# Moving the final norm of one half of the images out of the gated scan, to run stage by stage with that of the other half

**Profile.** One profiled execution on the slowest core, in us unless ns is written; L12 is line 12 of the kernel. 1 busy time (PEld: TensorE's weight loads), 2 busy tenths in 40 slices (PEclk: granted clock), 3 DMA queues, 4 the chain that ended last, 5 costly groups with the idle time before them and its releaser, 6 DMA issues.

```text
span 985.4 us, 20394 instructions
## 1 busy us (share of the span) xinstructions
PE 796.8 (81%) x7978; PEld 535.5 (54%) x7980; DVE 794.4 (81%) x2001; ACT 574.2 (58%) x859; POOL 244.6 (25%) x272
## 2 busy tenths in 40 slices
PE   3799999999999999999999979798667655543544
PEld 1577877877777777777777764483111111121222
DVE  8788889988888998888999965744459998989842
ACT  2277777677777777777766663214667636555002
POOL 6122222222222222222222211571201221124100
PEclk8699999999999999999999998799768765565656
DMA  8200000000000000002000000100005666556300
GB/s 225 65 1 3 1 2 2 2 1 3 1 2 2 2 2 1 3 1 103 1 3 2 1 2 4 46 1 0 2 0 97 129 128 126 95 100 128 80 0 17
DMA packets 11621, 34.13 MB, mean 35 GB/s; under 512 B 1879, under 2 KB 4359, under 8 KB 11271
## 3 DMA queue, kind: packets, MB, share of 16 engines
q0 software_dynamic: 5904, 21.24, 11.4%
q1 hardware_dynamic: 5623, 11.60, 4.0%
HBM read 10.81 MB, written 0.79 MB: 12 GB/s over the span
## 4 chain that ended last, share of the span: by engine, by line
PE 62%; DVE 22%; issue 5%; ACT 5%; POOL 2%; DMA 2%; POOLq 0%; SPq 0%; DVEq 0%; ACTq 0%
PE narrow L1453 5%; PE wide L1376 4%; PE scores_a L1425 4%; PE scores_b L1425 4%; PE last L1530 4%; PE scores_a L1412 3%; PE scores_b L1436 3%; PE scores_b L1412 3%; PE scores_a L1436 3%; PE narrow L1483 3%; DVE prod L991 3%; DVE prod L999 2%; PE last L1526 2%; PE wide L1516 2%; PE last L1503 2%
## 5 line engine op out<-in xcount | busy, mean ns | idle before, releaser
L376 POOL TENSOR_TENSOR stb<-stb,neg_half 128x4 f32<-128x4 f32 x48 | 48.4, 1007 | 253.2 <-DVE stb L679 253.2
L1104 ACT ACTIVATE d<-d 128x768 f32<-128x768 f32 x96 | 80.6, 839 | 18.4 <-DVE d L626 17.9
L1453 PEld LDWEIGHTS narrow<-v,pt 128*64 128x64 f32 x2304 | 78.7, 137 | 13.4 <-issue 13.4
L1453 PE MATMUL narrow<-v,pt 128*64 128x54 f32 x2304 | 84.9, 224 | 0.1
L371 POOL TENSOR_TENSOR sta<-sta,neg_half 128x4 f32<-128x4 f32 x48 | 48.9, 1018 | 104.8 <-DVE sta L566 104.8
L1111 ACT ACTIVATE pt<-scores_a 128x768 f32<-128x768 f32 x48 | 38.9, 810 | 56.6 <-PE scores_a L1436 56.6
L1120 ACT ACT_TABLE_LOAD x47 | 60.3, 1283 | 0.8
L1104 ACT ACT_TABLE_LOAD x46 | 59.0, 1283 | 0.8
L613 DVE TENSOR_REDUCE mx<-scores_a 128x12 f32<-128x768 f32 x48 | 46.0, 958 | 16.7 <-PE scores_a L1425 16.7
L1700 PE MATMUL scores_b<-xb,gates_w 128*32 128x512 bf16 x192 | 25.7, 543 | 40.4 <-DVE yo L1013 31.7
L1120 ACT ACTIVATE ga<-wide 128x512 f32<-128x512 f32 x48 | 28.7, 598 | 48.2 <-PE wide L1516 48.2
(11 more groups left out here) (330 smaller groups left out, 2168.2 us busy)
## 6 DMA issues: line engine op xcount, KB each, us to landing
gsum<-mag POOLq DMA_DIRECT2D x14, 512.0 KB, 4.6
ysum<-yo POOLq DMA_DIRECT2D x7, 768.0 KB, 5.8
ysum<-xd POOLq DMA_DIRECT2D x6, 768.0 KB, 5.8
gsum<-mag POOLq DMA_DIRECT2D x14, 256.0 KB, 4.7
wts<-in_wpack SPq DMA_DIRECT2D x6, 442.0 KB, 7.6
sed_w<-in_sed_in SPq DMA_DIRECT2D x1, 2304.0 KB, 8.0
graw<-in_gates_in SPq DMA_DIRECT2D x1, 1152.0 KB, 5.1
x_all<-in_x_tok SPq DMA_DIRECT2D x8, 96.0 KB, 2.9
```

Of the source, the lines that this page charges most:

```text
L1104: act.activation(d, d, ACT.Exp).then_inc(p_ready[u], 1)
L1453: op = pe.matmul(y_ps[64 * b:64 * b + 64, q * VO:(q + 1) * VO], t.pt[:, q, h, 64 * b:64 * b + 64], t.v[:, q, b, h * VO:(h + 1) * VO], star ...
```

**Old kernel.**

| what | value |
|---|---|
| time, median of 3 runs | 988.06 us (987.23 to 990.0) |
| the profiled execution: its own time | 987.27 us |
| the profiled execution: span of its instructions | 985.4 us |
| busy: TensorE / VectorE / ScalarE / GpSimd | 81% / 81% / 58% / 25% |
| mean granted TensorE clock, share of full speed | 0.865 |
| granted clock in the last five fortieths of the span, tenths | 6 5 6 5 6 |
| VectorE's last product of unit 7 ends, the adds that finish half 1 begin | at 944.5 us |
| tail of half 1: TensorE's first product begins | at 945.25 us |
| tail of half 1: ScalarE's scaling, squares and sums (L1311, L1317) | 965.00 to 969.7 us |
| tail of half 1: the last product is taken from PSUM by ScalarE | 981.71 to 982.3 us |

**Reference program.**

```python
def layernorm2d(x, w, b, eps=1e-05):
    mu = x.mean(axis=1, keepdims=True)
    var = ((x - mu) ** 2).mean(axis=1, keepdims=True)
    return (x - mu) / jnp.sqrt(var + eps) * w[None, :, None, None] + b[None, :, None, None]

def grn(x, gamma, beta, eps=1e-06):
    Gx = jnp.sqrt(jnp.sum(x * x, axis=(2, 3), keepdims=True))
    Nx = Gx / (Gx.mean(axis=1, keepdims=True) + eps)
    return gamma[None, :, None, None] * (x * Nx) + beta[None, :, None, None] + x

    ...
    out = gate_scan(xs, Ls, Gl, Gm, Gr, CHUNK)
    out = out * Us + xs * Ds
    out_y = out.reshape(B, 4, Din, H, W)
    y = jnp.einsum('bdchw,d->bchw', out_y, w_m)
    y = layernorm2d(y, ln_w, ln_b)
    y = grn(y, grn_gamma, grn_beta)
    return conv1x1(y, W_out)
```

**Patch.** Both tails at the end, stage by stage.

The calls of `tail(0, ...)` leave units 5, 6 and 7 on every engine. Behind unit 7, each engine runs each stage for half 0 and then for half 1. So that the two can be under way together, half 1 gets its own small tiles, its own tile for the normed values (over a gate tile that is no longer in use), its own PSUM banks (0 and 1) and its own semaphores. The arithmetic is the same.

```diff
+TAIL_BANK = (6, 0)
...
-        tvar = sb("tvar", [128, 2, 16])
-        rT = sb("rT", [16, 128])
-        gx = sb("gx", [128, 6, 8])
+        tvars = [sb(f"tvar{i}", [128, 2, 16]) for i in range(2)]
+        rTs = [sb(f"rT{i}", [16, 128]) for i in range(2)]
+        gxs = [sb(f"gx{i}", [128, 6, 8]) for i in range(2)]
...
+        yqs = [yq, gate[0][:, 0, :]]
...
@@ gpsimd
-                if u == 5:
-                    tail_rstd(0)
-                if u == 6:
-                    tail_norms(0)
...
-            tail_rstd(1)
-            tail_norms(1)
+            for hb in range(2):
+                tail_rstd(hb)
+            for hb in range(2):
+                tail_norms(hb)
@@ vector
-                if u == 6:
-                    tail(0, (2,))
...
-                if u in (5, 6):
-                    tail(0, (0,) if u == 5 else (3,))
...
-                if u in (5, 6):
-                    tail(0, (1,) if u == 5 else (4,))
...
-            tail(1, range(5))
+            for stage in range(5):
+                tail(0, (stage,))
+                tail(1, (stage,))
@@ scalar
-                if u in (6, 7):
-                    tail(0, (u - 6,))
                 first_guess(u)
-            tail(0, (2,))
-            tail(1, (0, 1, 2))
+            for stage in range(3):
+                tail(0, (stage,))
+                tail(1, (stage,))
@@ tensor
                     if hb == 0:
                         pe.wait_ge(y_added, Y_ADDED[3])
                     else:
-                        pe.wait_ge(out_ready, 2)
+                        for k in range(2):
+                            pe.wait_ge(gate_taken[k], (24, 21, 21)[k])
...
-                if u >= 5:
-                    tail(0, ((0,), (3,), (5,))[u - 5])
                 if u < 7 and u != 3:
                     gates(u + 1, (1, 2))
-                if u in (5, 6):
-                    tail(0, (1,) if u == 5 else (4,))
...
-                if u == 5:
-                    tail(0, (2,))
-            tail(1, range(6))
+            for stage in range(6):
+                tail(0, (stage,))
+                tail(1, (stage,))
```

More of the change, by code:

```diff
@@ L61 @@
 M_MEAN, M_VAR, M_RT, M_SPREAD, M_GM, M_OUT, M_ALL = (int(n) for n in np.cumsum([0, 1, 1, 1, 1, 1, 2]))
+A_YQ, A_NORM, A_SUM, A_OUT = 0, 3, 6, 12
 D_YC, D_VAR, D_RT, D_YN, D_V2, D_ALL = (int(n) for n in np.cumsum([0, 3, 1, 1, 3, 6]))
 X3_BANK = (3, 6, 7, 6, 7, 6)
+TAIL_BANK = (6, 0)
 PX_BANK = (4, 5, 6, 7, 6, 7, 6, 7)
@@ L253, in build @@
         sum_ready = sems("sum_ready", 2)
-        tail_pe, tail_dve = sem("tail_pe"), sem("tail_dve")
-        yq_ready, trstd_ready, v_norm, gx2_ready, gx_ready, out_ready = (
-            sem(n) for n in ("yq_ready", "trstd_ready", "v_norm", "gx2_ready", "gx_ready", "out_ready"))
+        tail_pe, tail_dve = sems("tail_pe", 2), sems("tail_dve", 2)
+        tail_act, tail_pool = sems("tail_act", 2), sems("tail_pool", 2)
         block = ctx.enter_context(nc.Block())
@@ L329, in _ @@
                 for i in range(4):
-                    sp.wait_ge(out_ready, 2 * hb + i // 2 + 1)
+                    sp.wait_ge(tail_act[hb], A_OUT + i // 2 + 1)
                     sp.dma_start(out[8 * (i % 2) + 4 * hb + 2 * (i // 2):8 * (i % 2) + 4 * hb + 2 * (i // 2) + 2].rearrange("b c y x -> c b (y x)"),
@@ L462, in tail_rstd @@
             def tail_rstd(hb):
-                pool.wait_ge(tail_dve, D_ALL * hb + D_VAR + 1)
-                pool.tensor_tensor(tvar[:, 1], tvar[:, 0], neg_half8[:], ALU.pow).then_inc(trstd_ready, 1)
+                pool.wait_ge(tail_dve[hb], D_VAR + 1)
+                pool.tensor_tensor(tvars[hb][:, 1], tvars[hb][:, 0], neg_half8[:], ALU.pow).then_inc(tail_pool[hb], 1)
             def tail_norms(hb):
-                pool.wait_ge(gx2_ready, 6 * hb + 6)
-                pool.tensor_tensor(gx[:, 1, 0:6], gx[:, 0, 0:6], half8[:, 0:6], ALU.pow).then_inc(gx_ready, 1)
+                pool.wait_ge(tail_act[hb], A_SUM + 6)
+                pool.tensor_tensor(gxs[hb][:, 1, 0:6], gxs[hb][:, 0, 0:6], half8[:, 0:6], ALU.pow).then_inc(tail_pool[hb], 1)
             def accumulate(dst, src, done):
@@ L1026, in tail @@
                 if 0 in stages:
-                    dve.wait_ge(tail_pe, M_ALL * hb + M_MEAN + 1)
+                    dve.wait_ge(tail_pe[hb], M_MEAN + 1)
                     if hb:
@@ L1031, in tail @@
                         cols = slice(512 * g, 512 * (g + 1))
-                        dve.scalar_tensor_tensor(yc[:, cols], B8[6][:], -1.0 / DIN, yc[:, cols], ALU.mult, ALU.add).then_inc(tail_dve, 1)
+                        dve.scalar_tensor_tensor(yc[:, cols], B8[TAIL_BANK[hb]][:], -1.0 / DIN, yc[:, cols], ALU.mult, ALU.add).then_inc(tail_dve[hb], 1)
                 if 1 in stages:
-                    dve.wait_ge(tail_pe, M_ALL * hb + M_VAR + 1)
-                    dve.tensor_scalar(tvar[:, 0], B8[6][:, 0:16], 1.0 / DIN, EPS, ALU.mult, ALU.add).then_inc(tail_dve, 1)
+                    dve.wait_ge(tail_pe[hb], M_VAR + 1)
@@ L1036, in tail @@
+                    dve.tensor_scalar(tvars[hb][:, 0], B8[TAIL_BANK[hb]][:, 0:16], 1.0 / DIN, EPS, ALU.mult, ALU.add).then_inc(tail_dve[hb], 1)
                 if 2 in stages:
-                    dve.wait_ge(tail_pe, M_ALL * hb + M_RT + 1)
-                    dve.tensor_copy(rT[:], B8[7][0:16, 0:128]).then_inc(tail_dve, 1)
+                    dve.wait_ge(tail_pe[hb], M_RT + 1)
+                    dve.tensor_copy(rTs[hb][:], B8[TAIL_BANK[hb] + 1][0:16, 0:128]).then_inc(tail_dve[hb], 1)
                 if 3 in stages:
-                    dve.wait_ge(tail_pe, M_ALL * hb + M_SPREAD + 1)
+                    dve.wait_ge(tail_pe[hb], M_SPREAD + 1)
@@ L1041, in tail @@
                     for g in range(G):
                         cols = slice(512 * g, 512 * (g + 1))
-                        dve.tensor_tensor(yq[:, cols], B8[6][:], yc[:, cols], ALU.mult).then_inc(tail_dve, 1)
+                        dve.tensor_tensor(yqs[hb][:, cols], B8[TAIL_BANK[hb]][:], yc[:, cols], ALU.mult).then_inc(tail_dve[hb], 1)
                 if 4 in stages:
                     def per_group(k):
-                        return gx[:, k, 0:6].rearrange("p (g b) -> p g b", b=2)
-                    dve.wait_ge(tail_pe, M_ALL * hb + M_GM + 1)
@@ L1049, in tail @@
-                    step(dve.tensor_scalar(gx[:, 2, 0:2], B8[7][:, 0:2], 1.0 / DIN, 1e-6, ALU.mult, ALU.add))
-                    step(dve.reciprocal(gx[:, 3, 0:2], gx[:, 2, 0:2]))
-                    step(dve.tensor_tensor(per_group(4), per_group(1), gx[:, 3, 0:2].unsqueeze(1).to_broadcast([128, G, 2]), ALU.mult))
+                        return gxs[hb][:, k, 0:6].rearrange("p (g b) -> p g b", b=2)
+                    dve.wait_ge(tail_pe[hb], M_GM + 1)
+                    step(dve.tensor_scalar(gxs[hb][:, 2, 0:2], B8[TAIL_BANK[hb] + 1][:, 0:2], 1.0 / DIN, 1e-6, ALU.mult, ALU.add))
@@ L1052, in tail @@
+                    step(dve.reciprocal(gxs[hb][:, 3, 0:2], gxs[hb][:, 2, 0:2]))
+                    step(dve.tensor_tensor(per_group(4), per_group(1), gxs[hb][:, 3, 0:2].unsqueeze(1).to_broadcast([128, G, 2]), ALU.mult))
                     step(dve.tensor_tensor(per_group(2), per_group(4), l3w[:, Q_GRN:Q_GRN + G].unsqueeze(2).to_broadcast([128, G, 2]), ALU.mult))
-                    step(dve.tensor_scalar(gx[:, 5, 0:6], gx[:, 2, 0:6], 1.0, None, ALU.add))
+                    step(dve.tensor_scalar(gxs[hb][:, 5, 0:6], gxs[hb][:, 2, 0:6], 1.0, None, ALU.add))
@@ L1056, in tail @@
                             j = 2 * g + b
-                            dve.tensor_scalar(yq[:, 256 * j:256 * (j + 1)].rearrange("p (y x) -> p y x", x=16),
+                            dve.tensor_scalar(yqs[hb][:, 256 * j:256 * (j + 1)].rearrange("p (y x) -> p y x", x=16),
                                               yc[:, 512 * g:512 * (g + 1)].rearrange("p (x y b) -> p b y x", y=16, b=2)[:, b],
-                                              gx[:, 5, j:j + 1], l3w[:, Q_GRN + G + g:Q_GRN + G + g + 1], ALU.mult, ALU.add).then_inc(tail_dve, 1)
+                                              gxs[hb][:, 5, j:j + 1], l3w[:, Q_GRN + G + g:Q_GRN + G + g + 1], ALU.mult, ALU.add).then_inc(tail_dve[hb], 1)
             for c in range(4):
@@ L1304, in tail @@
                         cols = slice(512 * g, 512 * (g + 1))
-                        act.wait_ge(tail_dve, D_ALL * hb + D_YC + g + 1)
-                        act.activation(yq[:, cols], yc[:, cols], ACT.Square).then_inc(yq_ready, 1)
+                        act.wait_ge(tail_dve[hb], D_YC + g + 1)
+                        act.activation(yqs[hb][:, cols], yc[:, cols], ACT.Square).then_inc(tail_act[hb], 1)
                 if 1 in stages:
@@ L1309, in tail @@
                         cols = slice(512 * g, 512 * (g + 1))
-                        act.wait_ge(tail_dve, D_ALL * hb + D_YN + g + 1)
-                        act.activation(yc[:, cols], yq[:, cols], ACT.Identity, scale=l3w[:, Q_LN + g:Q_LN + g + 1],
```

(48 more changed lines are left out.)

**Predicted.** VectorE was taken to bound units 5 to 7: about 16 us leave its path, the double tail gives back 10.5, net about 5.5 us faster. Predicted 982.6 us, between 979.5 and 986.5.

**Effect.** The kernel now needs 0.77% less time.

The changed kernel takes 980.46 us (median of 4 runs, 978.82 to 982.8) beside 987.72 us for the kernel before in the same comparison: a ratio of 0.9923 with a 95% interval of 0.9909 to 0.9938, so 7.3 us less. The profiled execution took 981.16 us, with a span of 979.3 us and a mean granted clock of 0.862.

The account below looks back on a forecast made before the run.

Parts of the forecast that it names:

- the second term: In the tail behind the scan: doing both halves there lengthens it by 9.6 us, perhaps 11; 10.5 in the net.
- What the tail cost in the scan: Units 5 to 7: half 0's tail costs VectorE 15.7 us of work and waits, about 16, all leaving the path.
- no new wait appears in the scan: Units 5 to 7: gates and guesses come earlier as TensorE and ScalarE drop their part, so no new scan wait.
- ScalarE starts its scaling: In the tail: half 1's products of squares start some 2 us late, so ScalarE starts about 1.6 us later.
- output products of half 0 start: End of the tail: ScalarE 6.3 us late, half 0's last product fills 2 us, so its products start 4.4 late.
- output products of half 1, behind them: End of the tail: they follow half 0's at the fast rate of the last row, 2 x 2.6 us.
- The upper end of 11 us: In the tail: it grows by perhaps 11 us, not 9.6, if GpSimd's second power runs slowly beside VectorE.
- The way to the slower side: In the tail: TensorE stays at low clock, last products take 20.4 us, not 12.3; kernel 991 us; slower had chance 0.05.

**Why the prediction was right, and where a size was off.**

**The main cause.** VectorE is the bound of units 5 to 7 of the scan, and half 0's tail stood between its instructions there. Without it the three units take 73.3 us where they took 89.1. The second tail behind the scan costs 7.9 us, since most of it runs in the gaps of the first one's chain. The sum is -7.9 us in the traces, near the -7.3 us of the times (987.72 to 980.46). With the tail of half 0 left out altogether the kernel took 972.3 us, so the two terms stand apart: some 16 us gained in the scan, some 8 given back at the end. The forecast was 982.6 us, 2.1 too high, and the error lies in the second term, forecast at about 10.5.

**What the tail cost in the scan: forecast 16 us, measured 15.8.** This term was read off the rows as work plus waits, and both halves of it hold: without the tail of half 0 in these units, VectorE is busy for 7.4 us less and idle for 8.4 us less. With VectorE's work put back alone, with nothing to wait for, units 5 to 7 grew by 7.3 us and the kernel took 987.72 us beside 979.75; in an earlier comparison the same kernel took 985.61, why is not shown. With all stages put back at their places, the four waits for TensorE's results in the tail were there again (3.0, 2.7, 1.7 and 0.9 us), and the units took 89.3 us. That half of the cost would not have shown in any count of VectorE's work.

**The forecast that no new wait appears in the scan: held.** In the changed kernel VectorE is busy for 72.86 of the 73.28 us of units 5 to 7. ScalarE's guess of unit 6 ends at 882.96 us and VectorE first needs it at 886.48; that of unit 7 ends at 906.65 and is first needed at 910.31.

**What the double tail gives back: forecast 9.6 to 11 us, measured 7.9.** This is the term that was mis-sized. The forecast let ScalarE start late and then do half 0's part ahead of half 1's, so that TensorE's output products of half 0 start 4.4 us late; those of half 1 follow them and add 5.2. Starts are counted from the adds that begin the tail:

| step | forecast | measured |
|---|---|---|
| ScalarE starts its scaling (20.6 us into the tail before) | 1.6 later | 0.9 earlier (19.65) |
| output products of half 0 start (30.2 before) | 4.4 later | 1.7 later (31.8) |
| output products of half 0 (7.1 before) | 7.1 | 8.0 |
| output products of half 1, behind them | 5.2 | 5.3 |

The last three rows give the sum: 4.4 + 5.2 = 9.6 us forecast, 1.7 + 0.9 + 5.3 = 7.9 measured. The step that failed is the first: the forecast let TensorE's products of squares of half 0 (24 small ones, which sum the squares for the norm) take 4.6 us, 2 more than the gap of 2.7 that they fill, and so made half 1 late. They took 3.0 us, and half 1's, which took 4.6 us before, took 4.3. The granted clock accounts for it. These are stretches of the kernel before: the mean's products, the gap behind them, the products of squares (columns: stretch, length, then busy us and instructions of TensorE, its weight loads, VectorE, ScalarE and GpSimd, then the granted clock, the DMA share and GB/s):

```profile
944.40:950.70 6.30, 5.45 (x6) 1.83 (x6) 1.91 (x4) 0.00 (x0) 0.00 (x0) 0.50 0.00 0
950.70:953.40 2.70, 0.00 (x1) 0.00 (x0) 1.89 (x3) 1.82 (x3) 0.00 (x0) 1.00 0.00 0
953.40:958.10 4.70, 4.63 (x24) 4.58 (x24) 0.00 (x0) 0.00 (x0) 0.00 (x0) 0.58 0.00 0
```

And of the changed kernel, the mean's products, then the products of squares of half 0 and of half 1:

```profile
930.40:936.50 6.10, 5.26 (x7) 2.19 (x8) 3.70 (x7) 1.82 (x3) 0.00 (x0) 0.50 0.00 0
936.50:939.50 3.00, 3.00 (x26) 3.00 (x24) 1.89 (x3) 1.83 (x3) 0.00 (x0) 0.90 0.00 0
939.50:943.70 4.20, 4.20 (x26) 4.11 (x25) 0.17 (x1) 0.00 (x0) 2.93 (x1) 0.62 0.00 0
```

The 5.46 us of the mean's products run at half the clock (1.2 GHz), and the clock rises to 2.4 GHz as they end. Before, TensorE then stood idle through the fast stretch and did the products of squares at a mean of 0.58. Now half 0's run in it, at 0.90, in 3.0 us, and half 1's begin 9.0 us into the tail in both kernels. In all these stretches length times granted clock is about the same: 4.63 x 0.58, 3.00 x 0.90 and 4.20 x 0.62 us are 2.7, 2.7 and 2.6. The clock fell again while TensorE was busy without a gap (4.20 of 4.20 us, at a mean of 0.62). The Trainium skill, page "TensorE: Matmul & The Clock Gate", section "What's actually happening", says that "the default state is throttled, and activity releases the throttle"; this trace agrees, with 0.50 while the mean's products run and 0.90 behind them. The gap of 2.73 us is there again when the tail of half 0 is left out, and half 1's products of squares take 4.3 us there, at 0.63. That the fast clock is what shortened them from 4.6 to 3.0 us is read from these stretches; no run changed the clock alone.

What did come late is ScalarE's part: the 4.6 us for half 0 stand ahead of those for half 1, close to the forecast 4.7. The upper end of 11 us allowed for a slow power on GpSimd, and it did not come: half 1's took 1.44 us, half 0's 1.32.

**The way to the slower side did not come.** The forecast named one way to a loss: all 24 output products at the low clock, for 20.4 us. They took 13.3 us: the first 5.3 us ran at a granted clock of 0.50, and then the clock rose, in the changed kernel:

```profile
962.20:967.50 5.30, 5.30 (x8) 2.04 (x9) 3.37 (x11) 0.00 (x0) 0.00 (x0) 0.50 0.01 3
967.50:970.30 2.80, 2.80 (x8) 1.23 (x7) 0.00 (x0) 0.60 (x1) 0.00 (x0) 0.94 0.26 68
970.30:975.60 5.30, 5.25 (x13) 1.89 (x11) 0.00 (x0) 1.21 (x3) 0.00 (x0) 1.00 0.28 75
```

Half 1's products, right behind half 0's, run at full clock throughout: 5.3 us for what took 7.1 us when it came first.

**What was ruled out.** The separate tiles, PSUM banks and semaphores make no difference that shows: with half 0's stages at their old places among them the kernel took 987.77 us, 0.999 (0.9974 to 1.0006) of the kernel before. Neither does moving the tail behind the scan suffice: with the two tails one after the other the kernel took 1002.06 us, as the end from the adds on then lasts 71.0 us where the alternating one lasts 48.9. So the gain needs both parts, the scan freed and the stages alternated.

**What to carry to other kernels.**

Work that is tucked between the instructions of the bounding engine costs its duration and its waits: here 7.4 us of work came with 8.4 us of idle time, as its stages waited for results of other engines. Where two independent chains end a kernel, try to alternate them stage by stage: here the second one cost some 8 us so (48.9 against 40.7 with one tail alone), and 30 in sequence (71.0). Before pricing what is put into a gap of TensorE, look at the granted clock in the gap and not only at the rate of the same products elsewhere.

**What the runs showed of the hardware that I had not expected.**

GpSimd's power of 128x6 values (square roots, taken as powers of one half) took 1.32 us in the tail, but 9.26 us in unit 6 of the kernel before, beside VectorE's scan. The timeline of the kernel before:

```profile
904.55 9.26 POOL L468 TENSOR_TENSOR gx<-gx,half 128x6 f32<-128x6 f32 x1
...
912.18 0.42 DVE L1003 TENSOR_TENSOR hst<-hst,prod 128x96 f32<-128x96 f32 x2
...
915.35 0.16 DVE L1049 TENSOR_SCALAR gx<-last 128x2 f32<-128x2 f32 x1 [2.75 <-PE last L1821]
```

The scan's last instruction ends at 912.6 us, the power at 913.8, 1.2 us later: about its whole length when it runs alone. With half 0's stages at the old places in the changed kernel's tiles, the power took 9.25 us and again ended 1.2 us behind the scan. The DMA engines do not explain it: they moved nothing from 908.5 to 911.5 us, in the middle of the power. VectorE then waits 2.75 us for what hangs on that power. So the scan seems to have held up the very result that it had to wait for next. The Trainium skill, "GPSIMD Engine Reference", section "1. Specifications", says that GpSimd's interfaces to SBUF are shared with VectorE, with contention when VectorE's instruction has two SBUF inputs; this trace agrees, as the scan's instructions beside the power have two SBUF inputs and the power lasted 7 times as long there. No run changed this alone, so it stays a reading of the trace.
